# Two small row transfers split, two weight loads moved to another queue, and two norms moved one step later, in the prologue of a vision-transformer kernel

## Chip, cores and metric

The kernel runs on one core of one Trainium2 chip. The time is the device time of one execution in microseconds; the median of several runs counts. All times below are microseconds from the start of the profiled execution's span unless marked otherwise.

## What is computed

32 images of 3 x 96 x 96 go through patch embedding, one attention block and one mixture-of-experts block. Cut to what matters:

```python
patches = ...                       # (32, 36, 768): 6 x 6 patches of 16 x 16 x 3
patch_emb = patches @ W + b         # b: one bias row of 256 for all patches
h = concat([class_token, patch_emb]) + pos_emb   # pos_emb: 37 rows of 256
h = concat([cls_tok, h])            # 38 rows of 256 for each image
h = h + attention(layernorm(h), w_q, w_k, w_v, w_u, b_u)   # 16 heads of 64, causal
h = h + experts(layernorm(h), ...)  # 8 experts, the best 2 for each row
```

## The kernel before

The 32 images are worked on in four groups of eight. A group is cut into three sub-blocks of 3, 3 and 2 images, that is 114, 114 and 76 rows of 256. A prologue, the turn named `FIRST`, embeds group 0 and makes its first Q and K; then a loop (`LOOP`, three turns) does the attention of one group and the embedding of the next; `LAST` does the attention of the last group; the experts follow. Each engine runs through the same list of steps (`first_steps` for the prologue) and executes its part of each, so the list is the order of work on every engine, and semaphores tie the engines together.

Every product that must be exact is three matmuls: a high half and a low half of both operands. ScalarE (ACT) copies a weight or a transpose into its high half (`weights_hi`, `tok_w_hi`, `take_hi`), and VectorE (DVE) subtracts for the low half (`weights_lo`, `tok_w_lo`, `take_lo`).

The prologue in order:
- SP issues six transfers of x (`load_x(0)`: three channels, two halves each; `s_x`), then six into `pos2` (one class token row and 36 copies of the bias row for each of three images), then `load_w` for `w_q` and `w_v`, the router weight `Wr`, and, once the three channels are reordered (`s_xr`), x of the next group and the zeroes for `Ys`. In `load_w`, `w_q`, `w_k` and `w_v` go as rows of 4 KB, `w_u` as rows of 1 KB.
- ACT issues one transfer for x, two for the patch weight (`tok_W_raw`), six into `pos` (a `cls_tok` row and 37 position rows for each of three images), and `load_w` for `w_k` and `w_u`. Only then come its first activations. POOL issues the `bu` transfer.
- Step `x` 0 to 5: TensorE (PE) transposes half a channel of patches, ACT takes the high half (`pTh`), DVE the low half (`pTl`). DVE reorders channels 0 and 1 before the first of these, and channel 2 inside step `x` 1, after a wait for its transfer. ACT splits the two halves of the patch weight after steps `x` 1 and `x` 3 and the high half of `w_q` (`weights_hi(0)`) after `x` 5; DVE makes the low halves of the patch weight after `x` 3 and `x` 5.
- Step `emb` 0, 1, 2: PE embeds the sub-blocks. At `emb` 0 DVE waits for `pos` and `pos2` (96 is six transfers of 16), adds them, and makes one half of `Wql`.
- Step `embedded` i: DVE adds `pos` to the embedding of sub-block i and makes its mean and variance (L1346 to L1305); POOL raises the variance to the power -0.5 (`rstd`, L686). After `embedded` 0 DVE makes the second half of `Wql`.
- Step `ln1` i: DVE waits for `rstd` of sub-block i and normalizes it into `xn` (L1355); POOL then adds `bu` to H.
- Step `xT` i: PE transposes `xn` of sub-block i, ACT takes the high half (and after `xT` 0 makes `Wkh`), DVE the low half.
- Steps `qa` and `ka` 0 to 3: PE makes half of Q and K; ACT copies them out, with `Wvh` ahead of the copy of `qa` 1 and `Wuh` ahead of that of `qa` 3. The loop's first step on PE waits until all of these copies are made.

Of the kernel before, what the change touches and what calls it, by code (L numbers as in the profile page):

```python
# [18 lines left out]
EMB = 256  # L19
TOK = GRID * GRID + 2  # L20
# [37 lines left out]
def vit_tower(nc, x, cls_tok, tok_W, tok_b, tok_class, tok_pos, w_q, w_k, w_v, w_u, b_u,  # L58
# [15 lines left out]
    with ctx:  # L74
        def sb(name, shape, dt=F32, where=ctx):
            return where.enter_context(nc.sbuf_tensor(name, shape, dt))

        def sem(name):
            return ctx.enter_context(nc.semaphore(name))
# [51 lines left out]
        def a(name, shape, dt=F32):  # L131
            return sb(name, shape, dt, only_a)
# [3 lines left out]
        pos = a("pos", [BM, EMB])  # L136
# [28 lines left out]
        pos2 = sb("pos2", [BM, EMB], F32, staged)[:]  # L165
# [37 lines left out]
        s_pos = sem("s_pos")  # L203
        s_pos2 = sem("s_pos2")
# [186 lines left out]
        class Turn:  # L391
# [28 lines left out]
            def tp_taken(self, n):  # L420
# [2 lines left out]
                return "tp" + e, sum(taker(u) == e for u in self.tp[:n + 1])  # L423

        first_steps = [("reorder", 0)] + [("x", i) for i in range(CK)] + [("emb", s) for s in range(NSUB)]
        first_steps += [("embedded", 0), ("ln1", 0), ("embedded", 1), ("ln1", 1), ("embedded", 2),
                        ("xT", 0), ("ln1", 2), ("xT", 1), ("xT", 2)]
        first_steps += [(k, m) for k in ("qa", "ka") for m in range(HK // 2)]
        FIRST = Turn(first_steps, {}, False)
# [61 lines left out]
        def load_expert(eng, e, k, done):  # L491
            for j, (w, kk) in enumerate(((W_gate, EK), (W_up, EK), (W_out, MK))):
                eng.dma_start(raw[k][:, j * 1024:(j + 1) * 1024].rearrange("p (k n) -> p k n", k=kk),
                              w[bass.ds(e, 1)].rearrange("a (k p) n -> p (a k) n", p=P)).then_inc(done[k], 16)
# [4 lines left out]
        def load_bias(eng, e, k):  # L499
            for j, b in enumerate((b_gate, b_up)):  # L500
                eng.dma_start(bgu[k][:, j, :], b[bass.ds(e, 1)].broadcast_to([P, MID])).then_inc(s_bias[k], 16)

        def all_bounds(eng):

            firsts = [eng.value_load(tab[0:1, 1, e:e + 1], min_val=e, max_val=MAXBLOCKS - 1) for e in range(1, EXPERTS)]
            return [0] + firsts + [eng.value_load(tab[0:1, 2, EXPERTS - 1:EXPERTS], min_val=EXPERTS, max_val=MAXBLOCKS)]
# [5 lines left out]
        def clear_tails(eng, experts, done):  # L512

            eng.wait_ge(s_tab, 1)
            eng.wait_ge(s_sent, GROUPS + 1)
            for e in experts:
                count = eng.value_load(tab[0:1, 0, e:e + 1], min_val=0, max_val=TOKENS)
                eng.dma_start(Xs[bass.ds(count + e * REGION, P), :], zero[:]).then_inc(done, 16)
# [32 lines left out]
        def load_w(eng, n):  # L551
            w, _, _, src = WA[n]
            eng.dma_start(src.rearrange("p (k n) -> p k n", k=w.shape[0] // P),
                          w.rearrange("(k p) n -> p k n", p=P)).then_inc(s_wa[n], 16)
# [4 lines left out]
        @block.sync  # L559
        def _(sp):  # L560
            def load_x(g):
                for c in range(CHANNELS):
                    for r in range(2):
                        sp.dma_start(X[r * XH:r * XH + XP, c, :], XD[bass.ds(g, 1), c, r].rearrange(
                            "a b h n -> (a b) h n")).then_inc(s_x[c], 16)

            load_x(0)
            sp.wait_ge(s_dset, 2)
            for i in range(3):
                sp.dma_start(pos2[i * TOK + 1:i * TOK + 2, :], tok_class[0]).then_inc(s_pos2, 16)  # L570
                sp.dma_start(pos2[i * TOK + 2:(i + 1) * TOK, :],
                             tok_b.rearrange("(a e) -> a e", a=1).broadcast_to([TOK - 2, EMB])
                             ).then_inc(s_pos2, 16)
            load_w(sp, 0)
            load_w(sp, 2)
            sp.dma_start(Wr[:], W_router.rearrange("(k p) e -> p k e", p=P)).then_inc(s_wr, 16)
            sp.wait_ge(s_xr, CHANNELS)
            load_x(1)
            sp.dma_start(Ys.rearrange("(b p) e -> p b e", p=P),
                          zero[:].rearrange("p (b e) -> p b e", b=1).broadcast_to([P, MAXBLOCKS + 1, EMB])  # L580
                          ).then_inc(s_ys0, 16)
            with sp.Fori(1, GROUPS - 1) as g:
                sp.wait_ge(s_xr, g * CHANNELS + CHANNELS)
                load_x(g + 1)

            sp.wait_ge(s_mm, LOOP.before(GROUPS - 2, "mm") + LOOP.mm.index(("emb", NSUB - 1)) + 1)
            load_expert(sp, 0, 0, s_raw)
            load_expert(sp, 1, 1, s_raw)

            sp.wait_ge(s_mm, LAST.start["mm"] + LAST.mm.index(("v", 2 * NSUB - 1)) + 1)  # L590
            for e in range(2):
                load_bias(sp, e, e)
            sp.wait_ge(s_mmdve, END["dve"])
            sp.dma_start(bo[:], b_out.rearrange("(a e) n -> a e n", a=1).broadcast_to([P, EXPERTS, EMB])
                         ).then_inc(s_bo, 16)

            clear_tails(sp, [0], s_tail0)
            at = all_bounds(sp)
            sp.wait_ge(s_scat[0], 48 * (GROUPS + 1))
            sp.wait_ge(s_tail0, 16)  # L600
            for e in range(EXPERTS):
                if e == 1:
                    sp.wait_ge(s_scat[1], 48 * (GROUPS + 1))
                    sp.wait_ge(s_tail, 16 * (EXPERTS - 1))
                with sp.Fori(at[e], at[e + 1]) as j:
                    row = (e * REGION + (j - at[e]) * P).with_bounds(min_val=0, max_val=EXPERTS * REGION - P)
                    sp.wait_ge(s_bT, j + 1)
                    sp.dma_start(xs[:], Xs[bass.ds(row, P), :]).then_inc(s_xs, 16)

            sp.wait_ge(s_bT, at[EXPERTS] + 1)  # L610
            sp.dma_start(xs[:], W_out[0, 0:P, :]).then_inc(s_xs, 16)
            for b in range(BLOCKS):
                sp.wait_ge(s_add, BLOCKS + b + 1)
                n = NS[b % NSUB]
                t0 = b // NSUB * GT + AT[b % NSUB]
                sp.dma_start(outd[t0:t0 + n, :], H[0:n, b, :]).then_inc(s_out, 16)
            sp.wait_ge(s_out, 16 * BLOCKS)
# [3 lines left out]
        def _(pool):  # L621
# [80 lines left out]
            def weights_lo(n):  # L702
                _, wh, wl, src = WA[n]
                pool.wait_ge(s_wahi, n + 1)
                pool.tensor_tensor(flat(wl), src, flat(wh).bitcast(F32), ALU.subtract).then_inc(s_walo2, 1)
# [37 lines left out]
        def _(act):  # L743
            def weights_hi(n):
                _, wh, _, src = WA[n]
                act.wait_ge(s_wa[n], 16)
                act.activation(flat(wh), src, ACT.Copy).then_inc(s_wahi, 1)
# [5 lines left out]
                load_tok_w(act, i)  # L753
            for i in range(3):
                act.dma_start(pos[i * TOK:i * TOK + 1, :], cls_tok[0]).then_inc(s_pos, 16)
                act.dma_start(pos[i * TOK + 1:(i + 1) * TOK, :], tok_pos[0]).then_inc(s_pos, 16)
            load_w(act, 1)
            load_w(act, 3)

            def tok_w_hi(i):  # L760
                act.wait_ge(s_wt[i], 16)
                act.activation(flat(Wth)[:, i * WH:(i + 1) * WH], tok_W_raw[:, i * WH:(i + 1) * WH], ACT.Copy
                               ).then_inc(s_wthi, 1)
# [404 lines left out]
        def _(dve):  # L1168
# [21 lines left out]
            def weights_lo(n, k):  # L1190

                _, wh, wl, src = WA[n]
                half = slice(k * 1024, k * 1024 + 1024)
                dve.wait_ge(s_wahi, n + 1)
                dve.tensor_tensor(flat(wl)[:, half], src[:, half], flat(wh)[:, half].bitcast(F32), ALU.subtract
                                  ).then_inc(s_walo, 1)
# [110 lines left out]
            def turn(T, g):  # L1307
                for kind, i in T.steps:
# [15 lines left out]
                        reorder(2)  # L1324
                    if T is FIRST and kind == "emb" and i == 0:

                        dve.wait_ge(s_pos, 96)
                        dve.wait_ge(s_pos2, 96)
                        dve.tensor_tensor(pos[:], pos[:], pos2, ALU.add).then_inc(s_posadd, 1)
                        dve.wait_ge(s_posadd, 1)  # L1330
                        weights_lo(0, 0)
# [9 lines left out]
                    if kind == "embedded":  # L1341
                        use = ("emb", i)
                        n = NS[i]
# [8 lines left out]
                    if kind == "ln1":  # L1352
                        n = NS[i]
# [9 lines left out]
                    if kind == "S":  # L1363
                        s, r = i // 4, i % 3
                        n = NS[s]
# [9 lines left out]
                    if kind == "AV":  # L1375
                        s, half, par = i // 4, i % 4 // 2, i % 2
                        n = NS[s]
# [14 lines left out]
                    if kind == "OT":  # L1392
                        s, half = i // 2, i % 2
                        n = NS[s]
# [3 lines left out]
                    if kind == "projected":  # L1398
                        use = ("proj", i)
                        n = NS[i]  # L1400
# [7 lines left out]
                    if kind == "ln2":  # L1408
                        n = NS[i]
# [4 lines left out]
                    if kind == "route":  # L1414
                        n = NS[i]
# [99 lines left out]
            for k in range(2):  # L1515
                for b in range(BLOCKS):
                    n, g, s = NS[b % NSUB], b // NSUB, b % NSUB
# [36 lines left out]
```

## Time and profile before

| | |
|---|---|
| runs | 514.77, 514.95, 519.24 us |
| median | 514.95 us |
| profiled execution | 519.46 us |
| its span, first to last instruction | 517.5 us |
| mean granted TensorE clock | 0.928 of full speed |
| PE busy | 424.4 us, 82% of the span |
| DVE busy | 278.2 us, 54% |
| ACT busy | 206.6 us, 40% |
| POOL busy | 168.1 us, 32% |

The profiled execution is one of the program, with the profiler on, and its time belongs to the longer ones. What lies between its own time and its span is 2 us. Busy time does not count the issuing of transfers: an engine whose queue is held at an issue looks idle. In the rows below an engine's name with a q (ACTq, SPq) is such an issue; q1 is the DMA queue that SP fills, q10 the one of ACT, q0 that of POOL.

### The profile page before, as it was taken

How to read it: one execution, taken by the hardware profiler on the slowest of the kernel's cores; microseconds unless marked ns; L12 is line 12 of the kernel's file. 1: busy time of each engine (PE TensorE's matmuls, PEld its weight loads, DVE VectorE, ACT ScalarE, POOL GpSimd, SP SyncE). 2: the span in 40 equal slices, each digit the busy share in tenths (PEclk: the TensorE clock that was granted, in tenths of full speed). 3: DMA queues.
4: the chain of work that ended last, by engine and by line, in shares of the span. 5: the costliest groups of instructions: out<-in, count | busy, mean ns of one | idle time of the engine just before them, and what ended most of it. 6: DMA issues, size and time to landing. Idle time of an engine off the chain costs nothing.

```text
span 517.5 us, 10147 instructions
## 1 busy us (share of the span) xinstructions
PE 424.4 (82%) x3032; PEld 371.5 (72%) x3032; DVE 278.2 (54%) x842; ACT 206.6 (40%) x534; POOL 168.1 (32%) x153
## 2 busy tenths in 40 slices
PE   1559999999999999999999998416999998999400
PEld 1458888997889988898988888315787876788300
DVE  3373374741565722666523664462677775777432
ACT  0427663435752436753435555201334442442100
POOL 3033022200051200042100447153067194552874
PEclk9979999999999999999999997756999998999855
DMA  7970021000110000010600120157354565332334
GB/s 198 361 279 8 6 84 31 4 2 2 59 56 4 0 1 1 1 49 8 236 1 1 35 87 11 28 159 262 99 172 126 188 193 189 96 82 64 93 97 119
DMA packets 29969, 45.15 MB, mean 87 GB/s; under 512 B 6016, under 2 KB 21025, under 8 KB 29790
## 3 DMA queue, kind: packets, MB, share of 16 engines
q1 hardware_dynamic: 13654, 19.20, 11.3%
q0 software_dynamic: 7824, 15.21, 9.8%
q10 hardware_dynamic: 8456, 10.36, 6.6%
q8 instruction: 12, 0.20, 0.1%
q14 instruction: 23, 0.19, 0.1%
HBM read 32.48 MB, written 12.22 MB: 86 GB/s over the span
## 4 chain that ended last, share of the span: by engine, by line
PE 60%; issue 13%; DMA 8%; POOL 7%; DVE 6%; ACT 3%; SPq 1%; ACTq 1%; POOLq 0%; DVEq 0%
PE bank L909 13%; PE bank L911 11%; PE bank L910 11%; PE bank L995 8%; PE bank L1019 5%; POOL raws L736 5%; DMA pos<-in_L_tok_pos_emb_dram 4%; PE bank L1006 3%; DMA xs<-Xs 3%; PE bank L1147 2%; PE bank L990 2%; DVE hid L1494 1%; PE bank L1031 1%; PE bank L918 1%; PE bank L1123 1%
## 5 line engine op out<-in xcount | busy, mean ns | idle before, releaser
L659 POOL DMA_INDIRECT Xs<-xn,pos_i x30 | 33.8, 1127 | 124.9 <-DVE pos_i L1283 117.3
L1369 DVE TENSOR_REDUCE rowmax<-bank 114x4 f32<-114x456 f32 (+1 forms) x48 | 27.6, 576 | 55.6 <-PE bank L995 53.6
L822 ACT ACTIVATE PP<-bank,nmax 114x114 f32<-114x114 f32 (+1 forms) x192 | 50.5, 356 | 7.8 <-DVE nmax L1373 7.4
L995 PE MATMUL bank<-KT,QT 64*114 64x114 f32 (+1 forms) x384 | 45.8, 259 | 0.0
L995 PEld LDWEIGHTS bank<-KT,QT 64*114 64x114 f32 (+1 forms) x384 | 37.8, 165 | 10.7 <-issue 10.7
L1019 PE MATMUL bank<-V,PP 114*114 114x65 f32 (+1 forms) x384 | 41.3, 251 | 0.2 <-ACT PP L832 0.2
L1019 PEld LDWEIGHTS bank<-V,PP 114*114 114x114 f32 (+1 forms) x384 | 38.8, 171 | 0.3 <-ACT PP L832 0.3
L676 POOL TENSOR_TENSOR Wgl<-raws,Wgh 128x1024 fp32r<-128x1024 f32 x8 | 19.2, 2394 | 58.2 <-ACT Wgh L860 53.6
L736 POOL DMA_INDIRECT raws<-Ys,posy_i x24 | 28.8, 1202 | 16.5 <-issue 16.5
L811 ACT ACTIVATE V<-bank 114x512 f32<-114x512 f32 (+1 forms) x24 | 14.3, 597 | 47.5 <-PE bank L911 47.5
L832 ACT ACTIVATE PP<-bank 114x456 f32<-114x456 f32 (+1 forms) x48 | 24.4, 509 | 20.0 <-PE bank L1006 19.8
L909 PE MATMUL bank<-Wuh,OTh 128*114 128x256 f32 (+1 forms) x96 | 29.1, 303 | 1.9 <-DVE OTl L1207 1.9
L909 PE MATMUL bank<-Woh,hTh 128*128 (+1 forms) x96 | 29.1, 303 | 1.5 <-DVE hTl L1498 1.5
L877 ACT ACTIVATE hTh<-bank 128x512 fp32r<-128x512 f32 x23 | 13.8, 599 | 39.5 <-PE bank L1147 39.5
L911 PE MATMUL bank<-Wuh,OTl 128*114 128x256 f32 (+1 forms) x96 | 28.5, 297 | 0.0
L910 PE MATMUL bank<-Wul,OTh 128*114 128x256 f32 (+1 forms) x96 | 28.5, 297 | 0.0
L686 POOL TENSOR_TENSOR rstd<-veps,minus_half 114x1 f32<-114x1 f32 (+1 forms) x12 | 7.6, 631 | 64.4 <-DVE veps L1305 64.4
L873 ACT ACTIVATE gact<-gsum 128x512 f32<-128x512 f32 x23 | 14.4, 627 | 33.4 <-DVE gsum L1489 33.4
L910 PE MATMUL bank<-Wol,hTh 128*128 (+1 forms) x96 | 27.2, 283 | 0.0
L911 PE MATMUL bank<-Woh,hTl 128*128 (+1 forms) x96 | 27.2, 283 | 0.0
L918 PE MATMUL bank<-ident,Xr 112*128 112x112 f32 x72 | 12.9, 301 | 15.4 <-DVE Xr L1295 9.5
L1006 PE MATMUL bank<-ident,PP 114*114 114x114 f32 (+1 forms) x192 | 25.3, 254 | 0.0
(201 smaller groups left out, 1264.0 us busy)
## 6 DMA issues: line engine op xcount, KB each, us to landing
Ys<-zero SPq DMA_DIRECT2D x1, 3584.0 KB, 20.6
X<-in_x_dram SPq DMA_DIRECT2D x24, 144.0 KB
raws<-in_L_ffn_W_gate_dram POOLq DMA_DIRECT2D x6, 512.0 KB, 4.4
raws<-in_L_ffn_W_up_dram POOLq DMA_DIRECT2D x6, 512.0 KB, 5.1
raws<-in_L_ffn_W_out_dram POOLq DMA_DIRECT2D x6, 512.0 KB, 6.5
Ys<-ysb ACTq DMA_DIRECT2D x24, 128.0 KB, 1.7
xs<-Xs SPq DMA_DIRECT2D x23, 128.0 KB, 2.1
bgu<-in_L_ffn_b_gate_dram ACTq DMA_DIRECT2D x6, 256.0 KB, 3.9
```

The source lines that it names most:

```text
L659: pool.indirect_dma_start(out=Xs, out_offset=bass.IndirectOffsetOnAxis(ap=pos_i[0:NS[s], k, s:s + 1], axis=0), in_=xn2[0:NS[s], s, :], in_ ...
L676: pool.tensor_tensor(lo, raw[k][:, j * 1024:(j + 1) * 1024], hi.bitcast(F32), ALU.subtract).then_inc(s_wlo, 1)
L736: pool.indirect_dma_start(out=gath[k][0:n, b, :], out_offset=None, in_=Ys, in_offset=bass.IndirectOffsetOnAxis(ap=posy_i[0:n, b // NSUB, k ...
L822: ins = act.activation(Pr[0:n, r, h * n:(h + 1) * n], T.bank_of(("S", i))[0:n, h * n:(h + 1) * n], ACT.Exp, bias=nmax[0:n, r, h:h + 1], sc ...
L832: act.activation(PT[0:n, r, 0:4 * n], T.bank_of(use)[0:n, 0:4 * n], ACT.Copy).then_inc(s_tpact, 1)
L909: pe.matmul(dst, a_hi, b_hi, start=first, stop=False)
L910: pe.matmul(dst, a_hi, b_lo, start=False, stop=False)
L911: return pe.matmul(dst, a_lo, b_hi, start=False, stop=last)
L995: ins = pe.matmul(dst[0:n, h * n:(h + 1) * n], QT[r, half * 4 + h, t], KT[r, half * 4 + h, t], start=False, stop=(h == 3))
L1006: ins = pe.transpose(T.bank_of(use)[0:n, h * n:(h + 1) * n], Pr[0:n, r, h * n:(h + 1) * n], ident[0:n, 0:n])
L1019: ins = pe.matmul(T.bank_of(use)[0:n, h * (HD + 1):(h + 1) * (HD + 1)], PT[0:n, r, h * n:(h + 1) * n], V[0:n, s, (half * 4 + h) * 2 + par, :],
L1369: dve.tensor_reduce(rowmax[0:n, r, :], T.bank_of(use)[0:n, 0:4 * n].rearrange("p (h k) -> p h k", h=4), AX.X, ALU.max).then_inc(s_rm, 1)
```

## The change

The transfer of 37 position rows becomes one of 32 and one of 5 rows, for each of three images; that of 36 bias rows becomes one of 32 and one of 4. ACT no longer issues `w_k` and `w_u`; SP issues all four attention weights, in the order `w_q`, `w_k`, `w_v`, `w_u`. In the prologue `ln1` 0 comes after `embedded` 1 and `ln1` 1 after `embedded` 2. DVE's two waits count nine transfers of 16.

```diff
-        first_steps += [("embedded", 0), ("ln1", 0), ("embedded", 1), ("ln1", 1), ("embedded", 2),
+        first_steps += [("embedded", 0), ("embedded", 1), ("ln1", 0), ("embedded", 2), ("ln1", 1),
                         ("xT", 0), ("ln1", 2), ("xT", 1), ("xT", 2)]
...
             for i in range(3):
                 sp.dma_start(pos2[i * TOK + 1:i * TOK + 2, :], tok_class[0]).then_inc(s_pos2, 16)
-                sp.dma_start(pos2[i * TOK + 2:(i + 1) * TOK, :],
-                             tok_b.rearrange("(a e) -> a e", a=1).broadcast_to([TOK - 2, EMB])
-                             ).then_inc(s_pos2, 16)
-            load_w(sp, 0)
-            load_w(sp, 2)
+                for a, b in ((2, 34), (34, TOK)):
+                    sp.dma_start(pos2[i * TOK + a:i * TOK + b, :],
+                                 tok_b.rearrange("(a e) -> a e", a=1).broadcast_to([b - a, EMB])
+                                 ).then_inc(s_pos2, 16)
+            for n in range(4):
+                load_w(sp, n)
...
             for i in range(3):
                 act.dma_start(pos[i * TOK:i * TOK + 1, :], cls_tok[0]).then_inc(s_pos, 16)
-                act.dma_start(pos[i * TOK + 1:(i + 1) * TOK, :], tok_pos[0]).then_inc(s_pos, 16)
-            load_w(act, 1)
-            load_w(act, 3)
-
+                for a, b in ((0, 32), (32, TOK - 1)):
+                    act.dma_start(pos[i * TOK + 1 + a:i * TOK + 1 + b, :], tok_pos[0, a:b, :]).then_inc(s_pos, 16)
...
-                        dve.wait_ge(s_pos, 96)
-                        dve.wait_ge(s_pos2, 96)
+                        dve.wait_ge(s_pos, 144)
+                        dve.wait_ge(s_pos2, 144)
```

## Rows read from the trace of the kernel before

**Rows 1.** The page's part 4: the chain that ended last, by engine.
```profile
PE 60%; issue 13%; DMA 8%; POOL 7%; DVE 6%; ACT 3%; SPq 1%; ACTq 1%; POOLq 0%; DVEq 0%
```
**Rows 2.** The chain that ended last, 0 to 40 us: start, us, what.
```profile
6.00 20.00 DMA pos<-in_L_tok_pos_emb_dram
```
**Rows 3.** Issues of `pos` (ns min/median/max, first and last start), then ACT's timeline.
```profile
L755 ACTq DMA_DIRECT2D pos<-in_cls_tok_dram x3: 349/1019/1305, 2.6 to 4.7; - x3
L756 ACTq DMA_DIRECT2D pos<-in_L_tok_pos_emb_dram x3: 249/377/1191, 3.6 to 6.0; - x3
...
7.22 5.42 ACTq L553 DMA_DIRECT2D KT<-in_L_attn_w_k_dram  x1
...
12.66 3.55 ACTq L553 DMA_DIRECT2D w_u_raw<-in_L_attn_w_u_dram  x1
16.26 0.32 ACT L791 ACTIVATE pTh<-bank 128x144 fp32r<-128x144 f32 x1 [14.17 <-issue]
```
**Rows 4.** DMA queues, 8 to 12 us, then 12 to 16: packets, MB, share.
```profile
q1 hardware_dynamic: 335, 0.81, 80.0%
...
q10 hardware_dynamic: 20, 0.02, 2.0%
...
q1 hardware_dynamic: 397, 1.40, 100.8%
```
**Rows 5.** Timeline of all engines, 8 to 22 us: start, us, instruction [idle before].
```profile
8.23 1.35 PE L918 MATMUL bank<-ident,Xr 112*128 112x112 f32 x6 [8.23 <-DVE Xr L1295]
10.18 0.56 DVE L1295 COPY Xr<-X 112x768 f32<-112x768 f32 x1 [2.21 <-DMA X<-in_x_dram]
...
17.30 0.55 DVE L1295 COPY Xr<-X 112x768 f32<-112x768 f32 x1
...
20.14 1.91 ACT L747 ACTIVATE Wqh<-QT 128x2048 fp32r<-128x2048 f32 x1
...
21.23 0.56 PE L909 MATMUL bank<-Wth,pTh 128*114 128x256 f32 x1 [1.49 <-DVE pTl L1337]
```
**Rows 6.** PE's timeline: matmuls 18, 36 and 54 of the embedding.
```profile
25.00 0.42 PE L911 MATMUL bank<-Wth,pTl 128*114 128x256 f32 x1
...
27.92 0.28 PE L911 MATMUL bank<-Wth,pTl 128*114 128x256 f32 x1
...
30.02 0.28 PE L911 MATMUL bank<-Wth,pTl 128*76 128x256 f32 x1
```
**Rows 7.** Timeline, 26 to 38 us: DVE and POOL, and the first Q matmul.
```profile
26.02 0.42 DVE L1329 TENSOR_TENSOR pos<-pos 114x256 f32<-114x256 f32 x1 [3.98 <-DMA pos<-in_L_tok_pos_emb_dram]
...
27.62 0.41 DVE L1346 TENSOR_TENSOR H<-bank,pos 114x256 f32<-114x256 f32 x1
...
28.93 1.22 DVE L1195 TENSOR_TENSOR Wql<-QT,Wqh 128x1024 fp32r<-128x1024 f32 x1
...
29.09 1.49 POOL L686 TENSOR_TENSOR rstd<-veps,minus_half 114x1 f32<-114x1 f32 x1 [22.43 <-DVE veps L1305]
...
30.95 0.42 DVE L1346 TENSOR_TENSOR H<-bank,pos 114x256 f32<-114x256 f32 x1
...
33.35 0.41 DVE L1346 TENSOR_TENSOR H<-bank,pos 76x256 f32<-76x256 f32 x1
...
37.18 0.62 PE L909 MATMUL bank<-xTh,Wqh 128*128 128x304 f32 x1 [0.81 <-DVE xTl L1207]
```
**Rows 8.** ACT's timeline, 41 to 50 us: the last weight split, the loop's reorder.
```profile
41.83 1.93 ACT L747 ACTIVATE Wuh<-w_u_raw 128x2048 fp32r<-128x2048 f32 x1
...
49.76 0.84 ACT L767 ACTIVATE Xr<-X 112x768 f32<-112x768 f32 x1
```
**Rows 9.** DMA issues (count, KB, us to landing), then the issue of `w_v`.
```profile
V<-in_L_attn_w_v_dram SPq DMA_DIRECT2D x1, 1024.0 KB, 13.8
w_u_raw<-in_L_attn_w_u_dram ACTq DMA_DIRECT2D x1, 1024.0 KB, 23.1
...
L553 SPq DMA_DIRECT2D V<-in_L_attn_w_v_dram x1: 465/465/465, 7.9 to 7.9; - x1
```
**Rows 10.** Stages: us, busy (x count) of PE, PEld, DVE, ACT, POOL; PEclk, DMA, GB/s.
```profile
37.00:40.30 3.30, 3.12 (x12) 3.12 (x13) 2.39 (x3) 1.20 (x2) 0.00 (x0) 0.50 0.16 56
40.40:45.50 5.10, 5.10 (x37) 4.93 (x36) 2.46 (x3) 4.73 (x8) 1.66 (x1) 1.00 0.03 10
```

## The prediction, made before the changed kernel was run

> **What bounds the kernel now.** I read the page first, then the chain that ended last, then the stage on that chain that the diff touches. The page puts 60% of the chain on TensorE (PE) [rows 1], so over the whole kernel PE's work counts most. But one stretch of that chain is no engine at all: from 6.00 us on it stands for 20.00 us on one transfer of position rows [rows 2]. It ends when `pos` is complete and VectorE (DVE) adds `pos2` at 26.02; the prologue ends with the first Q matmul at 37.18 [rows 7]. After that every queue works against the others and nothing is due at a fixed time, so a prologue that ends earlier moves all the rest by as much. The question is therefore how early the Q matmul can start.
>
> The chain names only the last waits. A second thing is late beside it: ScalarE (ACT). Its queue holds the DMA issues ahead of its first activation, and the reader is to see two very long ones: `w_k` for 5.42 us and `w_u` for 3.55 us. The first activation, for patch transpose 0, starts at 16.26 after 14.17 us of nothing but issue [rows 3], though PE had made that transpose from 8.23 on [rows 5]. Behind ACT everything is late: DVE reorders channel 2 of x only at 17.30, without a wait for a transfer, and the embedding starts at 21.23 [rows 5].
>
> Why the position rows take 20 us: in the stretch from 8 to 12 us ACT's DMA queue (q10) moved 20 packets, 0.02 MB, while SP's queue (q1) moved 0.81 MB, and 1.40 MB in the 4 us after that [rows 4]. That is 5 rows of 1 KB per us: what remains of 3 x 37 rows crawls at the pace of a single DMA engine that takes turns with q1's larger packets. `w_k`, behind them in the same queue, does not get through either, and that holds ACT at its issue.
>
> A rule of the Trainium skill names the same thing. "DMA: Bandwidth & Descriptors", section "Why a DMA increments its semaphore by 16 and not by 1", says that a transfer is shared among the largest number of engines up to 16 that divides its outer count. 37 rows would then go to one engine, 36 to 12, 32 to 16, 5 to 5 and 4 to 4; the trace's pace for 37 agrees. Of other counts the trace shows only that halves of x, 48 rows each, do move on many engines at once: 0.81 MB in 4 us [rows 4] is 40 times what q10 moved.
>
> **Part 1, ACT's two weight loads go to SP.** ACT loses 5.42 + 3.55 us of issue and gains three more small ones (nine for `pos` in place of six). The six begin at 2.6 and took 0.25 to 1.30 us each; three were slow (1.02, 1.30, 1.19, mean 1.17), three quick (0.25, 0.35, 0.38) [rows 3]. I take 0.6 us, nearer the quick ones, as the last of either line, at 4.7 and 6.0, stand behind 37-row transfers and no such transfer is left: 2.6 + 9 x 0.6 = 8.0 us. At 1.17 each it would be 13.1, at 0.25 it would be 4.9. Cover for 8.0: PE's first transpose starts at 8.23 anyway.
>
> From ACT's first activation to DVE's reorder of channel 2 the trace has 17.30 - 16.26 = 1.04 us [rows 3, 5], so ACT would allow the reorder at 9.7 or so. What is late next is channel 2 itself. DVE waited for channel 1 until 10.18 [rows 5]; channel 2 is 0.29 MB more, at the 0.81 MB in 4 us of q1 [rows 4] 1.5 us, thus 11.6. At the spacing of the first two channels (a reorder of 0.56 and a wait of 2.21, 2.77 us [rows 5]) it is 12.9. I take 12.0, nearer the first, since the position rows no longer compete on one engine. From reorder to embedding is 21.23 - 17.30 = 3.93 us, in which DVE works without a gap on pT low halves and `Wtl` [rows 5]. So the embedding starts at S = 12.0 + 3.93 = 15.9 in place of 21.2: **5.3 us** earlier (4.4 to 5.8).
>
> SP pays with three more small issues and two large ones; SP computes nothing, and behind them stand only `Wr`, `load_x(1)` and the zeroes for `Ys`. `load_x(1)` feeds ACT's next reorder, after the prologue at 49.76 [rows 8], some 41 after the change. Ahead of it and with it on q1 are 6 MB: 30 us at the low 0.2 MB/us, done at 33. Cost nothing, 8 us of cover. `w_q` keeps its place behind x, about 2 MB in all: at 0.2 MB/us from 2.8 to about 10, then faster (0.35 MB/us), some 15 us; ACT wants it at 20.14 - 5.3 = 14.8 [rows 5] and DVE at S + 0.8 only, and its result only at S + 4.2. Half a us late is covered.
>
> A rule speaks against this part. The Trainium skill, "DMA: Bandwidth & Descriptors", section "Issuing engines are not separate DMA queues", says that issuing from several engines saves only sequencer time, usually small beside the transfer. By it, moving two issues is worth little. The trace has 5.42 and 3.55 us for the two, on the engine that the embedding waits for; what is left without that gain is rival (f).
>
> **Part 2, 32 + 5 and 32 + 4 rows.** If these spread over the DMA engines, the 111 KB of position rows add 0.3 us at 0.35 MB/us behind `tok_W` and are there at about 9; the bias rows come behind x, at about 12.5. Both before S + 0.8 = 16.7, where DVE adds them. What does the late `pos` cost in the run before? PE finished embedding 0 at 25.00 + 0.42 = 25.42 [rows 6], S + 4.19; DVE took it at 27.62, since `pos` came at 26.02 and `Wql` (1.2 us) stands between [rows 7]. So 2.2 us at the head of the norms, if nothing else is late.
>
> **Part 3, the norm order.** I lay out the stage from S with durations of the run before. Embedding 0, 1 and 2 end at S + 4.19, S + 6.97 and S + 9.07 (25.42, 28.20, 30.30) [rows 6]. Adding, statistics and variance take DVE 28.93 - 27.62 = 1.31 us per sub-block, `Wql` 1.22, a normalization (xn) some 0.4, POOL's first power 1.49; from the addition of sub-block 2 to Q the trace has 37.18 - 33.35 = 3.83 us, with its own power, xn 2 and the last transposes in it [rows 7].
> Sub-block 0 added at 4.25; `Wql` 5.6 to 6.8; sub-block 1 added at 7.0 to 8.3; xn 0, whose power is ready at 7.2, from 8.4 to 8.8; sub-block 2 added at 9.1 to 10.4; from there xn 1 and the low half of transpose 0 fit into the wait for power 2, so 9.1 + 3.8: Q starts at S + 12.9. In the old order with an early `pos`, xn 0 waits to 7.3, sub-block 1 is added at 7.65, and sub-block 2 follows 33.35 - 30.95 = 2.4 us later [rows 7], at 10.05: Q at S + 13.9. The order is worth 1.0 us; what it delays, xn 0 by 1.1 us, hides behind sub-block 2. ACT's `Wkh`, a weight split of 1.9 us like the others [rows 8], comes behind the high half of transpose 0 and ends at S + 11.5, just as transpose 1 is ready. POOL's order changes only in that power 1 comes before the bias add of sub-block 0; both have room. Before: 37.18 - 21.23 = S + 15.95. So 3.1 us from parts 2 and 3.
>
> **Sum.** Q at 15.9 + 12.9 = 28.8 in place of 37.2: **8.4 us** (7.4 with channel 2 at 12.9, 8.9 at 11.5). After Q, `w_u` is wanted at Q + 4.65 (41.83 [rows 8]), that is at 33.4, and `w_v` one weight split earlier. 5.2 MB stand on q1 up to the end of `w_u`: 29 at 0.2 MB/us, about 20 at 0.35. Covered. The profiled execution took 519.46 us (span 517.5), the sum makes it 511.1. The runs shown are 514.77, 514.95 and 519.24, so the profiled one is one of the long ones; carried to the median, 514.95 - 8.4 = **506.5 us**. About 1%, 5.1 us, is what a measurement can tell from no change, so the bound for faster is 509.8.
>
> **TensorE's clock.** Two levels show in the stages. The embedding's first 18 matmuls start 0.22 us apart (21.23 to 25.00), the last 18 at 0.117 (27.92 to 30.02) [rows 5, 6]. After PE stood nearly idle before Q, 3.3 us at Q ran at a granted 0.50 (1.2 GHz) with 12 matmuls, the next 5.10 us at 1.00 (2.4 GHz) with 37 [rows 10]. I keep both stretches as long as they were. The idle before Q shrinks from 7 to 4 us; if the clock then stays up, PE gains 1.5 us, of which ACT's copies and weight splits up to the loop's first step leave 0.8. If the embedding stayed at the slow pace for all 54 matmuls, sub-block 2 would be done at S + 12 and Q at S + 15.8, 3 us lost.
>
> **Rivals.**
> (a) Slow issues. ACT's nine small issues all cost 1.17 us, ACT is free at 13.1, the reorder at 14.1, 2.1 us later: 508.6. For it: three of six were slow. Against: the two slowest stand where the 37-row transfers filled the queue. The embedding staying at the slow clock belongs to the same size, 509.5. Chance 0.11.
> (b) The clock stays up before Q: 505.7. Chance 0.08.
> (c) Splitting does nothing. The position rows still land at 26.02, whatever is issued around them. Then Q is reached by 26.02, pos, `Wql`, sub-block 0 added at 27.65, and from there 12.9 - 4.25 = 8.6 us less 0.4 us of waits for PE: 35.9. Only 1.3 us: 513.7. Against it: q10 moved 5 rows per us where position rows stood alone in it [rows 4]. Chance 0.06. The Trainium skill, "DMA: Bandwidth & Descriptors", section "Rules for kernel authors", has a rule this way: it advises against two transfers to disjoint halves of the partitions, as they serialize.
> (d) Slower: the weights wait in SP's single queue. ACT splits `w_u` ahead of the copies on which the loop's first step waits, so `w_u` later than 33.4 costs one for one; the gain is gone at 41.8, and over 1% is lost at 47. `w_u` took 23.1 us from issue to landing [rows 9]; if `w_u` took that once more after `w_v` (issued at 7.9, landed 13.8 us later, 21.7 [rows 9]), it would land at 44.8: 11.4 - 8.4 = 3.0 slower, 517.9, and if `w_k` ahead of it holds it another 5.42 us, 523.4. Against it: q1 alone moved 1.40 MB in 4 us [rows 4]. Chance 0.04.
> (e) The median falls on the longer level of the runs, 4.3 us up, 510.8. Chance 0.06.
> (f) ACT's start was not what held the embedding, which stays at 21.2; the 3.1 us of parts 2 and 3 remain, 511.9. Against it: no transfer is waited for between 10.18 and 17.30 [rows 5]. Chance 0.02.
>
> **How the numbers follow.** Forecast 0.63. Faster by over 1%: forecast, (a), (b): 0.82. Within 1%: (c), (e), (f): 0.14. Slower: 0.04. The range runs from the forecast with channel 2 at 11.5 and the clock kept, 505.2, less some tenths, to (e): 504.5 to 511.2; (c), (d) and (f), 0.12, stay outside.
>
> **What would show it.** In the changed profile: ACT's first activation at 8 to 10 us; the reorder of channel 2 at 11.5 to 13 with a wait for x as the cause; the first embedding matmul near 16 (if at 18, rival a); DVE's `pos` add without a wait; xn 0 after the addition of sub-block 1; Q near 28.8; one long issue or two on SP, harmless. Wrong it would be if `pos` still lands after 20 (c), if ACT waits for `w_q`, `w_k` or `w_u` (d), or if the gain at Q is there and gone at the loop's end.

## The result, and the profile after

The changed kernel took 511.95 us in the median of ten runs (509.78 to 513.65), the kernel before, run beside it, 517.13 (514.77 to 520.87): a ratio of 0.9898, 95% interval 0.987 to 0.9926, or 5.2 us. Forecast were 506.5 us, 8.4 us less, and a range of 504.5 to 511.2. The direction came, the time lies outside the range. Three more comparisons of the same two kernels, below, gave 0.9881, 0.9841 and 0.9846. The mean of all 26 runs of the changed kernel is 511.1 us, that of all 81 runs of the kernel before 517.9: 6.8 us. The three runs of the kernel before that stood ahead of the forecast had a median of 514.95, 3 us under that mean.

The page of the changed kernel shows the same balance as before, with 8.3 us less span. Some 2 us of that are not the change: the experts took 2 us longer in this profile of the kernel before than in a second one, below:

```profile
span 509.2 us, 10153 instructions
...
PE 61%; issue 13%; DMA 6%; POOL 6%; DVE 6%; ACT 3%; SPq 2%; ACTq 0%; POOLq 0%; DVEq 0%
```

Its chain of waits over the first 40 us (start, us, what). The 20 us on a position row transfer [rows 2] are gone; at the head now stand SP's issues of x and a wait of 7.86 us for x:

```profile
0.81 0.89 SPq L564
...
3.21 7.86 DMA X<-in_x_dram
11.09 0.57 DVE Xr L1294
11.79 1.37 PE bank L917 x6
```

ACT's issues of `pos` (ns min/median/max, first and last start), then ACT's and SP's timeline. ACT is done with nine issues at 6.7 and waits for PE; SP is held for 6.57 us at `Wr`; behind it stand only x of the next group and the zeroes, which are wanted much later [rows 3 are those of before]:

```profile
L758 ACTq DMA_DIRECT2D pos<-in_L_tok_pos_emb_dram x6: 322/338/610, 3.6 to 6.4; - x6
...
L756 ACTq DMA_DIRECT2D pos<-in_cls_tok_dram x3: 268/328/1020, 2.6 to 5.7; - x3
...
9.80 0.32 ACT L790 ACTIVATE pTh<-bank 128x144 fp32r<-128x144 f32 x1 [7.71 <-PE bank L917]
...
11.03 6.57 SPq L577 DMA_DIRECT2D Wr<-in_L_ffn_W_router_dram  x1
```

The timeline from x to Q, the lines that answer to [rows 5, 7]. Each reorder of x waits for its transfer, the last at 13.32 and not at 17.30 for ACT; `pos` is added without a wait; sub-block 0 waits for PE and no longer for `pos`; Q starts at 30.53 in place of 37.18:

```profile
8.15 0.56 DVE L1294 COPY Xr<-X 112x768 f32<-112x768 f32 x1 [3.95 <-DMA X<-in_x_dram]
...
11.09 0.56 DVE L1294 COPY Xr<-X 112x768 f32<-112x768 f32 x1 [2.38 <-DMA X<-in_x_dram]
...
13.32 0.56 DVE L1294 COPY Xr<-X 112x768 f32<-112x768 f32 x1 [1.24 <-DMA X<-in_x_dram]
...
16.98 0.56 PE L908 MATMUL bank<-Wth,pTh 128*114 128x256 f32 x1 [1.22 <-DVE pTl L1336]
...
17.71 0.42 DVE L1328 TENSOR_TENSOR pos<-pos 114x256 f32<-114x256 f32 x1
...
21.21 0.42 DVE L1345 TENSOR_TENSOR H<-bank,pos 114x256 f32<-114x256 f32 x1 [1.80 <-PE bank L910]
...
30.53 0.62 PE L908 MATMUL bank<-xTh,Wqh 128*128 128x304 f32 x1 [0.81 <-DVE xTl L1206]
```

The DMA queues from 8 to 12 us (packets, MB, share). Where q10 had moved 20 packets [rows 4], it now moves 130, and q1 with x on it 0.67 MB in place of 0.81. What q1 lost is not x: counted by size in the two traces, it moved 156 rows of x (3 KB) and 64 rows of `w_q` (4 KB) in this stretch before, 160 and 24 after:

```profile
q1 hardware_dynamic: 328, 0.67, 71.6%
q10 hardware_dynamic: 130, 0.09, 7.9%
```

### The profile page after: what moved, and what is told of

Same layout as the page of the kernel before. It is cut to its first block, busy times and chain, and to the rows that moved or that the text cites. A ratio compares the mean times of both kernels' runs of the same rounds, so it can differ in the third digit from the quotient of the medians.

```text
span 509.2 us, 10153 instructions
## 1 busy us (share of the span) xinstructions
PE 421.9 (83%) x3032; PEld 370.3 (73%) x3032; DVE 278.4 (55%) x842; ACT 206.5 (41%) x534; POOL 167.9 (33%) x153
## 3 DMA queue, kind: packets, MB, share of 16 engines
q1 hardware_dynamic: 14990, 21.29, 12.5%
## 4 chain that ended last, share of the span: by engine, by line
PE 61%; issue 13%; DMA 6%; POOL 6%; DVE 6%; ACT 3%; SPq 2%; ACTq 0%; POOLq 0%; DVEq 0%
PE bank L908 13%; PE bank L910 11%; PE bank L909 11%; PE bank L994 8%; PE bank L1018 5%; POOL raws L737 5%; PE bank L1005 3%; DMA xs<-Xs 3%; PE bank L1146 2%; PE bank L989 2%; DMA X<-in_x_dram 2%; PE bank L917 1%; DVE hid L1493 1%; DMA Ys<-ysb 1%; PE bank L1030 1%
## 5 line engine op out<-in xcount | busy, mean ns | idle before, releaser
L810 ACT ACTIVATE V<-bank 114x512 f32<-114x512 f32 (+1 forms) x24 | 14.3, 596 | 47.5 <-PE bank L910 47.5
L876 ACT ACTIVATE hTh<-bank 128x512 fp32r<-128x512 f32 x23 | 13.8, 598 | 38.6 <-PE bank L1146 38.6
L806 ACT ACTIVATE QT<-bank 128x304 f32<-128x304 f32 x32 | 13.7, 431 | 26.9 <-PE bank L910 26.9
```

## The experiments

Ratios are to the kernel before, run beside each version. Each profile is one execution; S is the first embedding matmul, Q the first Q matmul, V the loop's first value matmul, and c2 DVE's reorder of channel 2, all in us from the start of the span.

| version | c2 | S | `pos` added | Q | V | ratio (95%) |
|---|---|---|---|---|---|---|
| before | 17.30 | 21.23 | 26.02 | 37.18 | 46.18 | |
| before again | 18.05 | 21.98 | 25.84 | 37.01 | 46.81 | 1.0002 (0.9979 to 1.0025) |
| changed | 13.32 | 16.98 | 17.71 | 30.53 | 39.37 | 0.9898 (0.987 to 0.9926) |
| changed, second | 13.61 | 17.28 | 18.01 | 29.41 | 38.52 | 0.9881 (0.9854 to 0.9908) |
| changed, third | 13.88 | 17.55 | 18.27 | 29.91 | 39.01 | 0.9841 (0.9819 to 0.9864) |
| changed, fourth | 13.62 | 17.28 | 18.01 | 30.88 | 39.73 | 0.9846 (0.9821 to 0.9872) |
| rows split alone | 14.24 | 17.91 | 18.63 | 32.90 | 43.25 | 0.9936 (0.9914 to 0.9959) |
| loads on SP alone | 13.44 | 17.10 | 27.16 | 38.32 | 48.45 | 1.007 (1.0046 to 1.0094) |
| norm order alone | 17.59 | 21.53 | 26.89 | 36.91 | 46.46 | 0.9966 (0.9944 to 0.9989) |
| changed, old norm order | 12.63 | 16.30 | 17.03 | 30.09 | 39.66 | 0.9867 (0.9826 to 0.9908) |
| `pos` behind x | 12.47 | 16.13 | 16.86 | 29.04 | 38.87 | 0.9802 (0.975 to 0.9853) |
| `pos` behind x, again | 12.05 | 15.71 | 16.44 | 28.60 | 38.18 | 0.9827 (0.9805 to 0.985) |
| channel 2 on POOL | 14.91 | 19.01 | 19.74 | 31.69 | 41.42 | 0.9892 (0.9849 to 0.9935) |
| x from rows in a line | 11.44 | 15.11 | 15.84 | 27.56 | 36.66 | other pixels, not timed |
| half the patch weight behind x | 10.83 | 14.49 | 15.54 | 28.83 | 39.09 | 0.9823 (0.9798 to 0.9847) |
| the same, `w_q` ahead of `pos` | 11.22 | 15.45 | 19.37 | 29.30 | 39.43 | 0.9839 (0.9818 to 0.986) |

**The two kernels again.** No edit.

> The kernel before, unchanged, beside itself: a second profile of it and a ratio that shows what no change looks like. Both theories: ratio 1.00, interval over 1; first embedding matmul at 21.2 us and first Q matmul at 37.2 us within 0.3 us. If these two starts differ by more than 0.5 us from the first profile, single profiles can't be compared to tenths. The last stage (from the first gact to the end) may differ by 2 us; then the spread of the runs is made there.

Beside itself the kernel before gives 1.0002. Its S differs by 0.75 us from the first profile, more than expected, its Q by 0.17; so S of one profile is good to a us and no better. From the first to the last of ACT's activations in the experts (`gact`) it took 118.0 us where the first profile had 120.0; the four changed profiles have 118.0 to 118.8.

> The changed kernel, unchanged, a second profile and a second ratio. Theory 1, the gain of the prologue (first Q matmul 30.5 against 37.2, 6.65 us) is kept whole to the end: ratio 0.987, 510.5 beside 517.1. Theory 2, some of it is given back in the last stage: ratio 0.990 again, and the first gact about 6.5 us earlier than before but the end only 5 us earlier. First embedding matmul at 17.0, first Q matmul at 30.5, both within 0.3 us.

> The changed kernel a third time. So far the loop's first step on PE (first value matmul) comes 6.8 to 8.3 us earlier than in the kernel before (39.4, 38.5 against 46.2, 46.8), and the ratios were 0.9898 and 0.9881, 5.2 and 6.6 us. Theory 1, the gain of the prologue is kept and the rest is spread: ratio 0.986 to 0.990. Theory 2, over 2 us of it are given back on average after the prologue: ratio 0.990 or over again, with the value matmul at 39 or earlier.

> The changed kernel beside it on the same chip. Ratios so far 0.9898, 0.9881, 0.9841; theory (the gain is 6.5 to 7.5 us and the runs scatter about it): 0.986 to 0.988, channel 2 reordered at 12.6 to 13.9, embedding at 16.3 to 17.6, first Q matmul at 29.4 to 30.5.

The gain of the prologue is kept. V comes at 39.2 in the mean of four profiles and at 46.5 in that of two: 7.3 us. The times are 6.8 us apart in the mean of all runs, and single comparisons scatter from 5.2 to 8.2 us; the first of them was the smallest. The intervals of the first and the third do not even overlap, so the interval of one comparison says too little of how far the next may lie. From V to the end of the span the two profiles of before take 471.3 and 468.4 us, the four changed ones 468.8 to 470.7: no loss after the prologue shows.

**One part at a time.** Rows split alone:

```diff
-                act.dma_start(pos[i * TOK + 1:(i + 1) * TOK, :], tok_pos[0]).then_inc(s_pos, 16)
+                for a, b in ((0, 32), (32, TOK - 1)):
+                    act.dma_start(pos[i * TOK + 1 + a:i * TOK + 1 + b, :], tok_pos[0, a:b, :]).then_inc(s_pos, 16)
```

and `pos2` likewise; `load_w(act, 1)` and `load_w(act, 3)` stay.

> The kernel before with the 32 + 5 and 32 + 4 rows alone; w_k and w_u stay on ACT, the norm order stays. Theory 1: the 37-row transfers were all that stalled ACT at the issue of w_k. Then ACT issues nine small transfers and two weights without a stall, its first activation is at 9 to 10 us, pos is added without a wait; but w_k now moves beside x, so channel 2 of x comes at 14.5 in place of 13.3, embedding at 18.2, first Q matmul at 18.2 + 14.5 = 32.7: gain 4.5 us, ratio 0.991. Theory 2: ACT stalls at w_u's 1 KB rows whatever stands ahead of them, as SP stalls 6.6 us at Wr in the changed kernel. Then the first activation stays at 14 to 16 us, embedding at about 20, first Q matmul at 34.5: ratio 0.995.

Theory 1 held, Q at 32.90 for 32.7. ACT issues both weights in 0.94 us together and is free before PE is. So it was the 37-row transfers that stalled it, not the weights:

```profile
6.74 0.44 ACTq L553 DMA_DIRECT2D KT<-in_L_attn_w_k_dram  x1
7.21 0.50 ACTq L553 DMA_DIRECT2D w_u_raw<-in_L_attn_w_u_dram  x1
...
9.01 0.32 ACT L793 ACTIVATE pTh<-bank 128x144 fp32r<-128x144 f32 x1 [6.92 <-PE bank L920]
...
20.18 1.91 ACT L748 ACTIVATE Wqh<-QT 128x2048 fp32r<-128x2048 f32 x1 [2.95 <-DMA QT<-in_L_attn_w_q_dram]
```

The last line is what the move of the loads is for: `w_k` and `w_u` on ACT's queue now run beside x and `w_q`, and ACT waits 2.95 us for `w_q`.

Loads on SP alone: `for n in range(4): load_w(sp, n)` and none on ACT, rows whole.

> The kernel before with all four attention weights on SP alone; position rows stay 37 and 36 at a time, the norm order stays. Theory 1 (37 rows go through one DMA engine that takes turns with SP's packets): ACT is free at 7.2 us, channel 2 of x comes at 13 as before, embedding starts at 17, but pos lands at 22 to 26 and sets the rest: embedding 0 is taken at pos + 1.6, first Q matmul at pos + 11.2 = 33 to 37: ratio 0.992 to 1.00. Theory 2 (position rows were slow only because ACT's own w_k and w_u stood in the same queue): pos lands before 17, first Q matmul at 17 + 13.9 = 31, ratio 0.988.

Theory 1's mechanism, with a price above its bounds: `pos` at 27.16 in place of 22 to 26, and the kernel is **slower** by 0.7%. ACT is free at 8.93 and the embedding starts at 17.10, all of which DVE then gives back in one wait. The second line matters for the part on channel 2: its transfer came at 13.44 although the position rows were still 37 at a time.

```profile
8.93 0.32 ACT L789 ACTIVATE pTh<-bank 128x144 fp32r<-128x144 f32 x1 [6.84 <-PE bank L916]
...
13.44 0.56 DVE L1293 COPY Xr<-X 112x768 f32<-112x768 f32 x1 [2.16 <-DMA X<-in_x_dram]
...
27.16 0.42 DVE L1327 TENSOR_TENSOR pos<-pos 114x256 f32<-114x256 f32 x1 [9.25 <-DMA pos<-in_L_tok_pos_emb_dram]
```

Norm order alone, the first hunk of the diff:

> The kernel before with the norm order alone. pos still lands at 26 and sub-block 0 is added at 27.6; then all three embeddings are done. Theory 1: sub-blocks 1 and 2 are added without a wait for the power, at 30.2 and 31.9 in place of 31.0 and 33.4; first Q matmul at 36.1 in place of 37.1, ratio 0.998. Theory 2, the wait for the power is replaced by another: Q at 37, ratio 1.000.

From the `pos` add to Q it is 10.0 us in place of 11.2 (both profiles of before), as theory 1 has it; `pos` itself landed 0.9 us later in this execution. The ratio says 1.8 us, give or take 1.2. The changed kernel with the old order:

> The changed kernel with the norms in the old order. Theory 1, the later norms are worth the 1.0 us that the layout gave them: sub-block 2 is added 1.0 us later counted from the start of the embedding, first Q matmul about 1.0 us later than in the changed kernel (14.2 after the embedding's start in place of 12.1 to 13.5), ratio to before about 0.991. Theory 2, the wait for the power covers the difference: Q and the ratio (0.989) as with the new order.

S to Q is 13.8 us, but the four changed profiles scatter from 12.1 to 13.6 there, with the pace of the embedding. The last embedding matmul is free of that: from it to Q the four take 4.49 or 4.50 us, the old order 5.44. So the new order is worth 0.9 us; the ratio can't tell as little. The last embedding matmul and Q, of the changed kernel and then of the old order:

```profile
26.04 0.28 PE L910 MATMUL bank<-Wth,pTl 128*76 128x256 f32 x1
30.53 0.62 PE L908 MATMUL bank<-xTh,Wqh 128*128 128x304 f32 x1 [0.81 <-DVE xTl L1206]
...
24.65 0.28 PE L911 MATMUL bank<-Wth,pTl 128*76 128x256 f32 x1
30.09 0.62 PE L909 MATMUL bank<-xTh,Wqh 128*128 128x304 f32 x1 [0.81 <-DVE xTl L1207]
```

The parts alone make 3.3 gained, 3.6 lost and 1.8 gained, 1.5 us in sum; together they make 6.8. The move needs the split: alone it loses 3.6 us, while the split with it (changed, old norm order) gains 6.9 against 3.3 without it. The split needs nothing.

**What holds channel 2 of x.** `pos` behind x: the nine transfers go from ACT to SP, directly behind `load_x(0)`.

> The changed kernel with the nine transfers of pos issued by SP behind x, none by ACT. Theory A, x is slow because it is spread over only part of the DMA engines (its source's outer count is 8 images) and every row that others put on these same engines delays it: without the 111 KB of position rows beside it, channel 2 is reordered 0.3 to 0.7 us earlier, at about 12.8; w_q comes 0.5 to 1 us later and is still covered or costs under 0.5; first Q matmul 0.3 to 0.5 us earlier. Theory B, each transfer in a queue has a fixed time of over 1 us from the last one, whatever its size (x: six transfers in 10 us): channel 2 unchanged at 13.4, but 18 small transfers ahead of w_q push it past 20, and DVE waits for Wqh.

> The version with pos on SP behind x a second time, as its ratio (0.9802, 0.975 to 0.9853) was better than its profile: channel 2 reordered at 12.5, first Q matmul 29.0, value matmul at 38.9, no earlier than in the second profile of the changed kernel. Theory 1, the time follows the value matmul: ratio 0.985 to 0.988. Theory 2, it does more than the profile showed: 0.980 again.

Channel 2 comes at 12.47 and 12.05, earlier than in all four changed profiles, though one execution of the old norm order had 12.63 with the same transfers as the changed kernel. The version also holds back `w_q`, which stands behind `pos` in SP's queue: its first row moves at 12.7, where in the four changed profiles 16 to 24 of its rows had moved by 12. The two effects are not separated. Against the fixed time of theory B: 18 small transfers pushed `w_q` only to 17.4. The ratio was 0.9802, then 0.9827.

Channel 2 on POOL: `pool.dma_start` of its two halves ahead of the memsets, with a semaphore of their own.

> The changed kernel with channel 2 of the first x issued by POOL ahead of its memsets, in place of by SP. Theory A (x is held by the few DMA engines of SP's transfers): POOL's two transfers go to other engines, channel 2 is there before channel 1's reorder ends, at 10 to 11.5; channel 2 is reordered 2 us earlier, embedding starts at about 15, first Q matmul 1.5 to 2 us earlier, ratio 0.985. Theory B (all of memory or all engines are the limit in the first 12 us): channel 2 at 13 as before, ratio 0.989. What can spoil both: POOL's issue delays its memsets by 2 us, and PE's first transpose, which needs ident, from 8.7 to 9.

Neither theory. Channel 2 was there without a wait, but channels 0 and 1 were reordered only at 9.48 and 14.01: POOL's transfers ran in the same early us. That they took from the others is the likely reason and was not tested further. x as a whole was no sooner.

x from rows in a line: `load_x(0)` reads 48 rows of 3 KB that follow each other.

> The changed kernel in which the first six x transfers read the same number of bytes as 48 rows that lie one behind the other, so the first group's images are other pixels: only the prologue is read, the experts get other rows. The outer count of the source is now 48 in place of 8. Theory A (8 engines for x): the transfers spread over 16 engines, channels 0, 1, 2 are reordered at about 7, 8.5 and 10.5, first activation at 8.5, embedding at about 14.5. Theory B (bandwidth or a fixed time per transfer): reorders at 8, 11 and 13.4 as in the changed kernel.

Channel 2 at 11.44, 2.2 us before the mean of the changed kernel, with as many bytes in rows of the same 3 KB. The kernel computes with wrong pixels, and this is one execution. Half the patch weight behind x: `load_tok_w(sp, 1)` right after `load_x(0)`, then `pos`.

> As the version with pos behind x, and the second half of the patch weight also issued by SP behind x (ACT issues x's filler and the first half alone). Theory B (the rate at which transfers of x are issued or answered holds it): channel 2 at 12.5, Q at 29. What can spoil A: the second half comes too late for ACT (wanted before 13.5) and the embedding waits for Wtl.

Theory A for channel 2 (10.83, even earlier), and channel 1 is reordered at 8.55. The patch weight is the largest load beside x: from 4 to 8 us of the changed kernel ACT's queue moved 0.70 MB, most of it patch weight, and SP's 0.26. And yet Q comes at 28.83. In the timeline ACT and, behind it, DVE wait for `w_q`, a term for which the forecast took nothing:

```profile
10.83 0.56 DVE L1294 COPY Xr<-X 112x768 f32<-112x768 f32 x1 [1.29 <-DMA X<-in_x_dram]
...
17.24 1.92 ACT L753 ACTIVATE Wqh<-QT 128x2048 fp32r<-128x2048 f32 x1 [3.42 <-DMA QT<-in_L_attn_w_q_dram]
...
19.26 1.23 DVE L1194 TENSOR_TENSOR Wql<-QT,Wqh 128x1024 fp32r<-128x1024 f32 x1 [3.30 <-ACT Wqh L753]
```

The last kernel puts `load_w(sp, 0)` ahead of `pos` and `pos2`.

> As the last version (second half of the patch weight behind x on SP), but w_q goes ahead of the 18 small transfers of pos and pos2. In the last version the embedding began at 14.5, 2.5 to 3 us earlier than in the changed kernel, yet the first Q matmul came at 28.8, 0.6 to 1.7 earlier: ACT waited 3.4 us for w_q, and sub-block 0 was added only behind Wql at 20.4. Theory 1, w_q was the next bound: it lands by 15, Wqh at 15.2, Wql done by 18.6, sub-block 0 added at 18.8, first Q matmul at 14.5 + 12.8 = 27.3, value matmul at 36.5 to 37, ratio 0.979. Theory 2, what is gained moves to another wait: pos and pos2 now come late (after 17) and DVE waits for them in place of w_q, Q again at 28.5 to 29, ratio 0.983.

Theory 2. The wait moves from `w_q` to the bias rows and Q stays:

```profile
16.18 1.91 ACT L754 ACTIVATE Wqh<-QT 128x2048 fp32r<-128x2048 f32 x1 [1.48 <-DMA QT<-in_L_attn_w_q_dram]
19.37 0.42 DVE L1329 TENSOR_TENSOR pos<-pos 114x256 f32<-114x256 f32 x1 [3.12 <-DMA pos<-in_L_tok_b_dram]
```

Versions with `pos` behind x are the best measured, 0.980 to 0.984; the changed kernel had 0.984 and 0.985 beside two of them (third and fourth). The intervals overlap, so that they beat it is not shown. All beat the kernel before.

## Why the prediction came out as it did

**ACT's start: right.** It was to be at 8 to 10 us; it is at 9.80, 9.54, 9.26 and 9.45, set by PE. The nine issues took 0.46 us each (2.6 to 6.7) where 0.6 was taken. Rival (a) is out. So is rival (f), that ACT's start held nothing: with the loads moved alone, the embedding starts at 17.10.

**`pos`: right in what counts, wrong in its times.** It is added without a wait in all four profiles. It was to be complete at about 9, the bias rows at about 12.5; their semaphores are full at 12.7 to 13.3 and 14.3 to 15.6. (A transfer raises its semaphore in several increments as its parts land, and the trace keeps the time of each.) Rival (c), that splitting does nothing, is out: the split alone gains 3.3 us. 37 rows crawl and 32 + 5 don't, as the rule on the number of engines in the Trainium skill has it ("DMA: Bandwidth & Descriptors", section "Why a DMA increments its semaphore by 16 and not by 1"). The traces agree: for one image the transfers into `pos` leave 4 increments on their semaphore before and 24 after. The Trainium skill advises against two transfers to disjoint partition halves because both would use the same 16 engines (same page, section "Rules for kernel authors"). For 37 rows, which moved at 5 KB per us, that reason does not hold; here the measurement decides.

**Channel 2 of x: the step that failed.** Forecast 12.0, bounds 11.6 and 12.9; measured 13.32, 13.61, 13.88 and 13.62, mean 13.6, outside the bounds. With 0.3 us won back from the reorder to S, it puts Q at 30.2 in the mean where 28.8 was forecast, and the gain at Q at 6.9 us in place of 8.4. Two premises of the term were wrong:

- The price. I took 1.5 us for the 0.29 MB of channel 2, from the 0.81 MB that q1 moved in 4 us [rows 4]. But of these 0.81 MB only 0.48 were x (156 rows of 3 KB); 0.26 were already `w_q`, which moved beside x. For the same reason these 0.81 MB are no proof that x moves on many engines. At x's own share, 0.12 MB per us, channel 2 takes 2.4 us and comes at 12.6. This is still an estimate below what was measured.
- The reason for staying near the lower bound, that "the position rows no longer compete". In the kernel before nothing waited for channel 2, but the increments of its semaphore are in the trace: they are complete at 13.44 and 14.03 us in its two profiles, and at 13.41 with the loads moved alone. In the changed kernel they are complete at 13.3 to 13.9. So splitting the rows did not bring channel 2 earlier; its time was there in the kernel before, hidden behind ACT. It only changed how the time comes about: before, all increments but one had come by 12.43 and 12.85 and the last was 1.0 and 1.2 us behind, which fits one engine that is held by the 37 rows; after, the last two are 0.2 to 0.9 us apart, as if rows that are spread out now compete with all of x.

With the position rows behind x, channel 2 came at 12.47 and 12.05, 1.2 to 1.3 us earlier, as one counts the execution of the old norm order (12.63) with the four or not. So rows beside x cost it time whether 37 at a time or spread, if it is they and not `w_q`, which moved back as well. What limits x below them is only in part shown: rows in a line (outer count 48 in place of 8 images) bring 2.2 us, less traffic from the patch weight and `pos` together 2.8. By the rule of the Trainium skill on the number of engines, just cited, 8 images would mean 8 engines. The 2.2 us fit that, and so do the increments: one transfer of x leaves 9 on its semaphore (8, and one that comes 1 us after the issue), one from rows in a line 16. A version with true pixels on 16 engines wasn't made, and the version through POOL did not help.

**From the reorder to S: nearly right.** 3.93 forecast, 3.66 or 3.67 in all four.

**From S to Q: 12.9 in the mean, as forecast, and in part by luck.** The four have 13.55, 12.13, 12.36 and 13.60, none of them near the mean. The scatter is the pace of the matmuls. In the first profile 28 start in the first 6.0 us, in the second 25 in 4.3 us and then 31 in 3.4, the faster pace coming after 14 matmuls and not after 29 (columns: us, PE, PEld, DVE, ACT and POOL busy, PEclk, DMA, GB/s):

```profile
17.00:23.00 6.00, 6.00 (x28) 6.00 (x29) 3.94 (x8) 1.07 (x1) 0.31 (x1) 1.00 1.00 369
23.00:26.00 3.00, 3.00 (x27) 3.00 (x26) 2.25 (x6) 0.00 (x0) 1.43 (x2) 1.00 0.99 350
```

```profile
17.30:21.60 4.30, 4.30 (x25) 4.30 (x26) 2.81 (x5) 1.56 (x1) 0.00 (x0) 1.00 1.04 398
21.60:25.00 3.40, 3.40 (x31) 3.35 (x29) 3.11 (x9) 0.00 (x0) 1.56 (x2) 1.00 0.82 276
```

**The norm order: right.** 1.0 us forecast; 0.9 measured, counted from the last embedding matmul, and 1.2 from the `pos` add without the other two parts.

**Rival (b), the clock stays up before Q: no.** At Q of the changed kernel the granted clock is 0.50 (1.2 GHz), for 2.7 us where [rows 10] had 3.3:

```profile
30.50:33.20 2.70, 2.67 (x10) 2.67 (x11) 2.24 (x2) 0.74 (x2) 0.00 (x0) 0.50 1.07 368
```

In the second and third profiles Q starts at the fast pace and falls after 1.1 and 1.4 us, and the slow pace then lasts over 3 us. From Q to V these two take 9.1 us, the other two 8.8, so nothing is gained by it.

**Rival (d), the weights wait in SP's queue: not in this kernel.** `w_u` landed 14.7 us after its issue, at about 25, for 33.4. But `w_q`, for which "half a us late is covered" stood, was waited for by 0.34 and 0.52 us in two of four profiles and became the bound as soon as x came earlier.

**The reference time: the other term that was off.** 506.5 was 514.95 less 8.4. From 517.9, the mean of 81 runs, it would have been 509.5, within the range, and 1.6 us from the mean measured. I named the longer runs as rival (e), one level 4.3 us up with a chance of 0.06; the 81 runs show no such level as an exception but a spread from 514.8 to 521.5 in which the median of three was low. The page's own execution, 519.46, was a hint that 514.95 was not the middle. Of the 5.4 us by which 511.95 missed 506.5, 2.2 are this reference (517.13 beside it), 1.5 the gain at Q that did not come, and 1.7 the smallest of four comparisons, which the others did not repeat.

## What to carry to other kernels

Before a transfer is priced by the pace of its queue, see what else that queue moved in the stretch; here a third of the bytes belonged to another transfer. And look up when it landed in the run before, even if nothing waited for it: once the first wait is gone, that landing is the next bound. A fix that frees an engine can be worth less than nothing without the one that brings its data early; here the move of the loads lost 3.6 us without the split. And a median of three runs with a spread of 4 us is no base for a range of 7.

## What the runs showed of the hardware

An engine's issue of a transfer can stall behind older transfers in its queue: 5.42 us for `w_k` behind 37-row transfers, 0.44 for the same behind 32 + 5. It does not last until they have landed; ACT was past `w_k` at 12.64, and `pos` was complete at 26.0. SP stalled likewise for 6.57 us at the small `Wr` behind `w_u` with its 1024 rows of 1 KB, and took 0.77 us for it where `w_u` was on ACT's queue (rows split alone). In the changed kernel the DMA moved 246 GB/s from 4 to 8 us and 210 from 8 to 12, with its engines counted busy for most of the time, and 379 from 12 to 16 us; why the early pace is so much lower stays open.
